# Attention pipeline with the second query half one pair late, expert weight rows corrected on GpSimd, and a later weight product

**Trace summary.** How to read it: one execution, slowest core, us unless ns; L and a number is a source line. 1 busy time by engine, 2 the same in 40 slices (tenths; PEclk the granted TensorE clock), 3 DMA queues, 4 the chain that set the end, 5 groups by cost and what they waited for, 6 DMA issues and landing times.

```text
span 573.5 us, 13927 instructions
## 1 busy us (share of the span) xinstructions
PE 408.8 (71%) x3902; PEld 299.2 (52%) x3903; DVE 401.4 (70%) x1122; ACT 292.3 (51%) x567; POOL 316.9 (55%) x356
## 2 busy tenths in 40 slices
PE   3566759889698796996969639200398988999436
PEld 2333337556465564664647427100287887989312
DVE  2585968957599676686793677750087989889547
ACT  3536857757375796674746521400154555545202
POOL 7001315645355354577537977777237878887810
PEclk9777999989699899899998959655599999999855
DMA  5820001400000000000034011132212233232166
GB/s 184 193 28 2 0 1 10 140 2 1 0 1 0 2 1 1 1 0 2 1 61 134 19 48 51 53 98 78 75 43 81 80 88 90 79 90 81 46 219 234
DMA packets 44239, 33.22 MB, mean 58 GB/s; under 512 B 17702, under 2 KB 37161, under 8 KB 44201
## 3 DMA queue, kind: packets, MB, share of 16 engines
q1 hardware_dynamic: 39594, 23.24, 15.9%
q0 software_dynamic: 4608, 9.51, 5.0%
HBM read 18.98 MB, written 13.73 MB: 57 GB/s over the span
## 4 chain that ended last, share of the span: by engine, by line
PE 31%; POOL 19%; DVE 17%; issue 13%; DMA 10%; ACT 6%; SPq 3%; ACTq 1%; POOLq 0%; DVEq 0%
POOL zbuf L489 10%; PE SC L585 9%; PE MX L585 8%; PE PV L585 8%; DMA QK<-mx 8%; POOL ybuf L573 5%; DVE mx L1269 3%; PE PR L585 3%; DVE EL L1291 3%; SPq L391 2%; ACT EH L988 2%; DVE mx L1276 2%; DVE TOK L1534 1%; ACT E L987 1%; DVE TOK L1539 1%
## 5 line engine op out<-in xcount | busy, mean ns | idle before, releaser
L585 PE MATMUL SC<-QK 128*128 128x512 f16 x320 | 95.5, 403 | 33.7 <-DMA QK<-mx 28.0
L987 ACT ACTIVATE E<-SC 128x512 f32<-128x512 f32 x128 | 76.9, 601 | 77.3 <-PE SC L585 71.8
L530 POOL TENSOR_TENSOR EL<-E,EH 128x1024 f32 (+1 forms) x32 | 68.1, 2127 | 84.4 <-ACT EH L988 84.4
L585 PE MATMUL PV<-VH,EH 128*128 128x129 f16 x512 | 100.0, 231 | 3.3 <-issue 3.3
L585 PE MATMUL PV<-VL,EH 128*128 128x128 f16 x512 | 99.3, 226 | 0.0
L585 PE MATMUL PV<-VH,EL 128*128 128x129 f16 x512 | 99.2, 227 | 0.0
L573 POOL DMA_INDIRECT ybuf<-QK,yid x80 | 86.3, 1079 | 18.3 <-issue 12.5
L1269 DVE TENSOR_REDUCE mx<-MX 128x1 f32<-128x1024 f32 x64 | 77.9, 1218 | 19.8 <-PE MX L585 19.7
L988 ACT ACTIVATE EH<-SC 128x512 f32 (+1 forms) x128 | 77.0, 601 | 0.0
L489 POOL DMA_INDIRECT zbuf<-ZZ,posi x64 | 64.5, 1008 | 18.9 <-issue 18.9
L585 PE MATMUL MX<-EL,EH 128*128 x640 | 59.4, 246 | 1.6 <-DVE QK L1491 1.6
(11 more groups left out here) (197 smaller groups left out, 842.1 us busy)
## 6 DMA issues: line engine op xcount, KB each, us to landing
EH<-zbuf SPq DMA_DIRECT2D x40, 130.0 KB, 2.2
X<-in_x_dram SPq DMA_DIRECT2D x4, 512.0 KB, 5.7
zbuf<-zer SPq DMA_DIRECT2D x16, 128.0 KB, 3.0
X<-in_L_ffn_W_dram SPq DMA_DIRECT2D x1, 2048.0 KB
EL<-ybuf SPq DMA_DIRECT2D x4, 512.0 KB, 5.5
EH<-ybuf SPq DMA_DIRECT2D x4, 512.0 KB, 8.8
out_dram<-X SPq DMA_DIRECT2D x8, 256.0 KB, 2.7
ybuf<-QK,yid POOLq DMA_INDIRECT x80, 2.3
```

The source lines that it names most:

```text
L530: nc.gpsimd.tensor_tensor(EL[:, u % 2, ds(i * 2, 2), c], E32h[1], EH[:, u % 2, ds(i * 2, 2), c], ALU.subtract).then_inc(e32_free[1], 1)
L585: return nc.tensor.matmul(o, w, r, start=start, stop=stop)
L987: nc.scalar.activation(E32h[h][:, p, :], SC[:, p, :], ACT.Exp, scale=sc)
```

**Timings so far.**

| what | value |
|---|---|
| median of 3 runs | 575.36 us (573.5 to 575.47) |
| the profiled execution's own time | 575.23 us |
| its span in the profile | 573.5 us |
| TensorE (PE) matmuls busy | 408.8 us, 71% |
| VectorE (DVE) busy | 401.4 us, 70% |
| GpSimd (POOL) busy | 316.9 us, 55% |
| ScalarE (ACT) busy | 292.3 us, 51% |
| chain that ended last, by engine | PE 31%, POOL 19%, DVE 17%, issue 13%, DMA 10%, ACT 6% |
| granted TensorE clock, mean | 0.865 of full speed |

**Task.**

```python
# x: (4, 128, 32, 32); xf = x as (n, c, 1024)
theta = jnp.einsum('ec,ncs->nse', theta_w, xf)      # 64 channels
phi = jnp.einsum('ec,ncs->nes', phi_w, xf)
f = softmax(jnp.einsum('nse,net->nst', theta, phi) / scale, axis=-1)
y = jnp.einsum('nst,nct->ncs', f, xf)
x = x + jnp.einsum('oc,ncs->nos', proj_w, y)
...
t = tokens(x)                                       # (4, 1024, 128)
t = t + attention(layernorm(t), Wk, bk, Wq, bq, Wv, bv)
...
# feed-forward on xf = layernorm(t), per token
gate_logits = xf @ Wg + bg
top_w, top_i = jax.lax.top_k(gate_logits, 2)
top_w = softmax(top_w)
for e in range(8):
    h = gelu(xf @ W1[e] + b1[e])                    # 512 hidden
    out = out + w_dense[:, e:e + 1] * (h @ W2[e] + b2[e])
t = t + out
```

**Patch.** The second query half of every pair of key blocks is scored, exponentiated and subtracted one pair later: pair i of a step handles the second half of pair i-1, and pair 0 that of the unit before's last pair. The row of the second query half is therefore waited for in pair 1, and the outputs wait for the second half's low parts only in pair 2, the first that reads them. After the last unit, VectorE makes the low part of its last pair. On VectorE the eviction of the values moves behind the residual, and the low part of the first half ahead of the Newton steps. The first row of each expert weight is zeroed in its broadcast copy and subtracted on GpSimd instead of VectorE, and the transposes and the product of the query and key weights move from step -1 into step 0.

```diff
@@ -197,6 +197,7 @@
         aug_copied = sem("aug_copied")
         gram_full = sem("gram_full")
         w1_in = sem("w1_in")
+        w1_zeroed = sem("w1_zeroed")
         w1_augmented = sem("w1_augmented")
         wt_full = sem("wt_full")
         w_hi = sem("w_hi")
@@ -339,8 +340,21 @@
 
             return mx_base(s) + (1 if s + 2 < B else 0)
 
-        def layer(w):
-            return 0 if w < B else 1
+        def first_half(g, p):
+
+            return g * 4 + (p - 1)
+
+        def second_half(g, p):
+
+            if isinstance(g, int) and g == PAIRS * UNITS - 1:
+                return g * 4 + p + 3
+            return g * 4 + (p + 5)
+
+        def late_pair(u, a, i):
+
+            if isinstance(i, int) and i == 0:
+                return None if a is None else (a, PAIRS - 1)
+            return None if u is None else (u, i - 1)
 
         def expert_registers(engine, name, n):
             return [engine.alloc_register(f"{name}{b}") for b in range(n)]
@@ -523,19 +537,19 @@
                     nc.gpsimd.tensor_tensor(ZZ[:, t, P + 1:2 * P], Z[:, :, 1:P], ZZ[:, t, 1:P], ALU.subtract) \
                         .then_inc(z_split, 1)
 
-                def e_low(i):
-
-                    pool.wait_ge(sc_free, i * 4 + (2 * T * u + 6))
+                def e_low(w, i):
+
+                    pool.wait_ge(sc_free, second_half(i + PAIRS * w, 1) + 2)
                     c = slice(HALF, S)
-                    nc.gpsimd.tensor_tensor(EL[:, u % 2, ds(i * 2, 2), c], E32h[1], EH[:, u % 2, ds(i * 2, 2), c],
+                    nc.gpsimd.tensor_tensor(EL[:, w % 2, ds(i * 2, 2), c], E32h[1], EH[:, w % 2, ds(i * 2, 2), c],
                                             ALU.subtract).then_inc(e32_free[1], 1)
 
                 def pair(i, before):
                     if before is not None:
                         normalise(*before)
                         split(*before)
-                    if u is not None:
-                        e_low(i)
+                    if late_pair(u, a, i) is not None:
+                        e_low(*late_pair(u, a, i))
 
                 if s < UNITS - 1:
                     def low_weights(i):
@@ -544,9 +558,28 @@
                         c = ds(i * S, S)
                         nc.gpsimd.tensor_tensor(W1L[:, c], Xw[:, c], W1H[:, c], ALU.subtract).then_inc(wexp_lo, 1)
 
+                    if s == 3:
+                        pool.wait_ge(w1_in, 16 * (2 + E))
+                        for t in W10b:
+                            nc.gpsimd.memset(t[0:1, :], 0.0).then_inc(w1_zeroed, 1)
+                        pool.wait_ge(w1_zeroed, 2)
+
+                    def expert_rows(i):
+
+                        c = slice(i * S, (i + 1) * S)
+                        nc.gpsimd.tensor_tensor(Xw[:, c], Xw[:, c], W10b[i // 2][:, i % 2 * S:(i % 2 + 1) * S],
+                                                ALU.subtract).then_inc(w1_augmented, 1)
+
                     pair(0, before)
+                    if s == 3:
+                        expert_rows(0)
                     if s == 5:
                         low_weights(0)
+                    if s == 3:
+                        for i in range(1, PAIRS):
+                            pair(i, (a, i - 1))
+                            expert_rows(i)
+                        continue
                     with pool.Fori(1, PAIRS) as i:
                         pair(i, None if a is None else (a, i - 1))
                         if s == 5:
@@ -601,10 +634,6 @@
                     for t in range(T):
                         last = nc.tensor.transpose(MX[:, t * P:(t + 1) * P], X[:, v, t * P:(t + 1) * P], ident32[:])
                     last.then_inc(mx_full, 1)
-                    if s == -1:
-                        pe.wait_ge(augmented, 1)
-                        nc.tensor.transpose(GR[:, 0:P], W32[:, 2, :], ident32[:])
-                        nc.tensor.transpose(GR[:, P:2 * P], W32[:, 3, :], ident32[:]).then_inc(aug_full, 1)
 
                 lay = None if v is None else 0 if v < B else 1
                 if v == B:
@@ -663,16 +692,20 @@
                                   KH[:, m % 3, h * HALF:(h + 1) * HALF], True, True)
                     last.then_inc(mx_full, 1)
 
-                def scores(i, p, h):
-
-                    w = u % 3
+                def scores(x, i, p, h):
+
+                    w = x % 3
+                    n = i + PAIRS * x
                     kh = KH[:, w, ds(i * 256 + p * P, P)]
                     kl = KL[:, w, ds(i * 256 + p * P, P)]
-                    pe.wait_ge(sc_free, i * 4 + (2 * T * u + 2 * h + p + 1))
+                    if h == 0:
+                        pe.wait_ge(sc_free, p + 1 if x == 0 and isinstance(i, int) and i == 0 else first_half(n, p))
+                    else:
+                        pe.wait_ge(sc_free, second_half(n, p))
                     c = slice(h * HALF, (h + 1) * HALF)
                     o_ = SC[:, p, :]
                     mm(o_, kh, QH[:, w, c], True, False)
-                    if u >= B:
+                    if x >= B:
                         mm(o_, kh, QL[:, w, c], False, False)
                         last = mm(o_, kl, QH[:, w, c], False, True)
                     else:
@@ -742,17 +775,18 @@
 
                 late_rank = s == UNITS - 1
 
-                def pair(i, first):
+                def pair(i, first, second=False, rest=False):
+                    late = late_pair(u, a, i)
                     if first and u is not None:
                         pe.wait_ge(row_in[0], 16 * PAIRS * (u + 1))
                     if u is not None:
-                        scores(i, 0, 0)
+                        scores(u, i, 0, 0)
                     if first and v is not None and v < B:
                         residual_stream()
                     if v is not None and v >= B and not (first and late_rank):
                         transposes(i)
                     if u is not None:
-                        scores(i, 1, 0)
+                        scores(u, i, 1, 0)
                     if first and m is not None:
 
                         for h in range(3):
@@ -761,18 +795,20 @@
                         maxima(i, 0)
                     if first and a is not None:
 
-                        for p in range(2):
-                            pe.wait_ge(e32_free[p], PAIRS * (a + 1) + 1)
+                        pe.wait_ge(e32_free[0], PAIRS * (a + 1) + 1)
                         pe.wait_ge(pr_free[2], uses_before(a + 3, 2) + 1)
+                        pe.wait_ge(w_ready, 2)
+                    if rest and a is not None:
+                        pe.wait_ge(e32_free[1], PAIRS * (a + 1) + 1)
                     if a is not None:
                         outputs(i, 0)
                     if first and late_rank:
                         rank(0)
                         transposes(i)
-                    if first and u is not None:
+                    if second and u is not None:
                         pe.wait_ge(row_in[1], 16 * PAIRS * (u + 1))
-                    if u is not None:
-                        scores(i, 0, 1)
+                    if late is not None:
+                        scores(*late, 0, 1)
                     if first and v is not None and v < B:
 
                         pe.wait_ge(w_ready, 1)
@@ -781,8 +817,8 @@
                         values(i)
                     if m is not None:
                         maxima(i, 1)
-                    if u is not None:
-                        scores(i, 1, 1)
+                    if late is not None:
+                        scores(*late, 1, 1)
                     if v is not None and v < UNITS:
                         projected("queries", i)
                     if a is not None:
@@ -793,11 +829,16 @@
                         logits(i)
 
                 pair(0, True)
-                with pe.Fori(1, PAIRS) as i:
-                    pair(i, False)
-                if s == -1:
+                if s == 0:
+                    pe.wait_ge(augmented, 1)
+                    nc.tensor.transpose(GR[:, 0:P], W32[:, 2, :], ident32[:])
+                    nc.tensor.transpose(GR[:, P:2 * P], W32[:, 3, :], ident32[:]).then_inc(aug_full, 1)
+                pair(1, False, second=True)
+                if s == 0:
                     pe.wait_ge(aug_copied, 1)
                     mm(GR[:, 2 * P:3 * P], WT32[:, 0, :], WT32[:, 1, :], True, True).then_inc(gram_full, 1)
+                with pe.Fori(2, PAIRS) as i:
+                    pair(i, False, rest=True)
                 if v == UNITS + 1:
                     rank(1)
 
@@ -975,17 +1016,20 @@
                         cp(KH[0:CE, v % 3, c], product_[0:CE, :], 1 / WS)
                         cp(KL[CE:P, v % 3, c], product_[CE:P, :], 1 / WS).then_inc(pr_high[bank], 1)
 
-                def exponentials(i, p, h):
-
-                    n = i * 4 + (2 * T * u + 2 * h + p + 1)
-                    sc = SCALE[0 if u < B else 1]
+                def exponentials(x, i, p, h):
+
```

(84 more changed lines are left out.)

**Estimate beforehand.** The prediction took TensorE to be bound at each unit change by the second-half score row's DMA. It summed 24 + 5 = 29 us, less 3 us for new waits, to 26 us: 549 us, 8 times in 10 between 538 and 562 us.

**Outcome.** The edit saved 5.6% of the run time.

| | before | after |
|---|---|---|
| median of the timed runs | 575.06 us | 542.02 us (541.75 to 543.58) |
| span in the profile | 573.5 us | 540.1 us |
| TensorE matmuls busy | 408.8 us | 397.8 us |
| VectorE busy | 401.4 us | 403.1 us |
| GpSimd busy | 316.9 us | 339.8 us |

The ratio after to before is 0.9436, with a 95% interval of 0.941 to 0.9461: 33 us less.

A forecast was written before the change was run, and what follows sets the result against it.

The forecast's parts named there:

- the boundary wait: At each change of unit TensorE waits for the second-half score row's DMA, 28.0 us over eight units; old unit's late scores fill it.
- the first unit: Its boundary wait should only change its name, as VectorE holds this unit; so 24 us of the 28 count as gained.
- the expert rows on GpSimd and the later weight product: Remove ScalarE's wait of 4.3 us and a wait of 4.6 us at the start; counted as 5 us for both.
- 3 us for new waits: Deducted from the gain for new waits on buffers, since VectorE evicts the values later.
- The danger it named: Later value eviction and GpSimd corrections hold TensorE 1.3 us in some 28 pairs: 36 us lost, 582 us; chance of slower 0.04.
- the scatters on GpSimd: From about 315 us they bind, 1.3 us each without a gap; they start earlier by whatever the units give.
- the side parts: Expert rows on GpSimd and later weight product, counted as 5 us, with 3 us taken off for new buffer waits.

**Why the time fell by 33 us, and where the forecast of 26 us was off.**

The main cause: at each of eight unit boundaries TensorE waited for small DMAs (a median of 4.5 us from issue to landing), 28.0 us in all, and the change hid this wait behind work that was ready. The DMAs carry the score row of the second query half, made from the last maxima of the step before. Moving only this wait back by one pair, from pair 1 to pair 0 of each step, took the changed kernel from 542.0 to 570.6 us, with 28.0 us of waits. In a kernel with the late second half as its only change, the same move took it from 542.0 to 578.5 us, where the kernel before took 576.4 us. That kernel with the late half alone is as fast as the whole change.

Stretches below are times between markers that all the kernels have, VectorE's scaling of the second half's maxima once in each step; the unit stretches run from the first of these markers to the first scatter.

The prediction went point by point as follows.

- It said that the boundary wait, 28.0 us over eight units, binds TensorE, and that the old unit's last pair fills it. Right: the line is gone from the waits, and the unit stretches shrank from 262.3 to 229.2 us. The row is asked for 6.5 us later at unit 2 (it had estimated 8), enough for waits of up to 4.4 us.
- It counted only 24 of the 28 us, with nothing for the first unit because VectorE was busy for 18.47 of 20 us there. This was mis-sized. The first unit's stretch fell by 3.6 us, from 29.97 to 26.41 us, and with the late second half as the only change to 26.65 us. The row was also misread: the slice it quoted, 60 to 80 us, does not hold this wait, which ended at 51.2 us. In the slice that does, VectorE was busy for 13.09 of 20 us, so it was not the limit across the boundary (us, busy PE, PEld, DVE, ACT, POOL, granted clock, DMA share, GB/s):

```profile
40.00:60.00 20.00, 12.98 (x71) 6.86 (x70) 13.09 (x20) 12.25 (x27) 2.13 (x1) 0.83 0.02 1
```

- It priced a boundary at its wait. Against the kernel before, this was the larger miss: 33.1 us left the stretches where 28.0 us of waits were hidden, and putting 30.4 us of waits back into the kernel with the late half alone cost 34.0 us. But in the changed kernel, with its other three parts, putting 28.0 us of waits back cost 26.5 us of the stretches and 28.6 us of the time, which is about the wait's own length. So the part above the wait belongs to a boundary in the old arrangement of VectorE, expert rows and weight product, and not to every boundary. What it consists of is not isolated. One candidate is that the other engines run dry and have to be refilled: in the 5 us around one wait, VectorE was busy for 1.24 us and ScalarE for 1.37 us, ScalarE then stood 4.04 us for the scores, and its waits for scores in the attention steps fell from 71.8 to 29.3 us. Another is the slower matmuls at the lower clock: matmul busy time rose by 15.4 us where the waits cost more than their length, and by 8.0 us where they did not.
- It counted 5 us for the expert rows on GpSimd and the later weight product. This step failed. It had GpSimd's four subtractions at 2.1 us each and nothing of them on the path. They took 2.3 to 3.3 us each, behind two clears of 1.8 us and in line with GpSimd's other work. The last ended at 167.4 us, 4.6 us into the next step and in the chain that ended last, and ScalarE's wait for the rows grew from 4.3 to 5.8 us. With the rows back on VectorE the kernel took 540.9 us, no slower than 542.0 us. The later product cleared a wait of 4.6 us, yet the first of the markers came only 1.7 us earlier, and with the product, the rows and VectorE's order all put back the time was the same. These parts gained 8 us only while the boundary wait was kept (570.6 against 578.5 us). That they shorten work which is the limit only beside the wait is argued, and which of them does it is open.
- It took off 3 us for new waits, as VectorE evicts the values later. New waits came to some 2 us: TensorE's waits for evictions of queries and keys went from 7.2 to 8.4 us, and 1.1 us for those of the values are new. No time was lost by them that can be seen, as the kernel with the late half alone, which has VectorE's old order, took the same 542.0 us. The danger it named, a new wait of TensorE of 1.3 us in each of some 28 pairs, thus did not come about. VectorE itself paid in another place. In VectorE's new order the first half's low-part subtraction stands ahead of the Newton steps; it took 1392 ns on average instead of 1220, and waited 11.9 us for ScalarE instead of 0.4. In every run with the old order it took 1220 to 1222 ns on average. The six in the changed kernel that took over 1.6 us (1.61 to 2.36 us) all ran while GpSimd was on a subtraction of 128x1024 elements. The new order was not run by itself, so what it costs in time stays open.
- It said that the scatters on GpSimd pass the gain through. Right: the first scatter came 34.8 us earlier, the last 33.9 us, the end 33.4 us.

The forecast of 549 us was 7 us high: the boundary was under-priced by 9 us (24 against 33), and the side parts were over-priced by 2 us net (5 less 3 against none). Two misses in opposite directions partly cancelled.

The granted clock was a tempting second explanation. Before, it stood between its two levels of 1.2 and 2.4 GHz, at 0.62 to 0.88 of full speed, in the 5 us stretches during and just after a wait of 3 to 4 us; after the change matmul busy time was 11 us less. With additional matmuls issued into the kernel before during seven of the waits the clock held full speed (2.4 GHz) there, the real matmuls took some 7 us less by estimate, and the kernel took 574.1 us against 575.6 us, a gain of 0.4 to 4.1 us by the interval. So the lower clock came with the idle time and was mostly without a price: what the faster matmuls gave came back as waits for VectorE (13.7 instead of 7.2 us).

The Trainium skill, "TensorE: Matmul & The Clock Gate", section Terms, puts the penalty at the throttled time multiplied by the clock share lost. By that the additional matmuls should have brought an estimated 12 us, since the loss of clock times length over units 0 to 6 falls from 17 to 5 us; the runs show 1.5 us, with 4.1 us as the upper end of the interval, and the measurement decides. The Trainium skill, "DMA: Bandwidth & Descriptors", section Rules for kernel authors, advises to issue a DMA early, compute, and wait on its semaphore late; the runs agree, with 28.6 us for one wait moved by one pair.

**What to carry to other kernels.**

When a small DMA closes a dependency between two pipeline steps, look for a piece of the old step that can be held back and run while it is in flight, and ask for the data one iteration later; here that alone was worth 6%. Take the wait's line as a first price of such a boundary, and check it by the time between two markers that the kernels before and after both have: 30.4 us of waits cost 34.0 us in one arrangement of the other engines, and 28.0 us cost 26.5 us in another. Measure side parts on top of the main one, since what helped by 8 us beside the wait was worth nothing without it.

**What the runs showed of the hardware that was not expected.**

- A higher granted clock brought almost nothing here, as TensorE then waited for VectorE instead: the clock rows went from 0.62 and 0.88 to 1.00, and the time moved by 1.5 us of 575.6.
- The four row DMAs carry 0.2 KB each and took a median of 4.5 us from issue to landing, and up to 5.5 us for the slowest at unit 2.
- GpSimd's subtractions of 128x1024 elements took 2.1 us in the low parts (one of them 3.1 us), but 2.3 to 3.3 us for the expert rows. VectorE's low-part subtraction, 1.22 us at the median, took up to 2.36 us in the changed kernel, and up to 2.97 us in the other kernels with its new order. The slow ones of the changed kernel ran beside a subtraction on GpSimd: the one at 208.20 us took 2.36 us while GpSimd's ran from 207.35 to 209.48 us, and the one at 185.33 us, beside an idle GpSimd, took 1.23 us. That the one slows the other was not tested by a run.
